# A routed feed-forward stage: the fifth sweep over the experts replaced by a table of late groups

## The chip, the cores and the metric

The kernel runs on one core of a Trainium2 chip. The metric is the device time of one execution in microseconds, the median of several runs. The engines are TensorE (PE in the profile, with its weight loads as PEld), VectorE (DVE), ScalarE (ACT), GpSimd (POOL) and SyncE (SP). Each works through its own instruction list in order and waits on semaphores for the others. SP, ACT and POOL also issue DMA transfers, each on a queue of its own.

## The reference

Three blocks, each behind a layer norm and added to the residual `x` of 8 x 512 tokens of 128 numbers: a feed-forward block with routed experts, a recurrent block, and the same feed-forward block again. The change touches only the two feed-forward blocks, called stage 0 and stage 1 here:

```python
def _ffn(x, w1, b1, w2, b2):
    return jax.nn.gelu(x @ w1 + b1, approximate=False) @ w2 + b2
probs = jax.nn.softmax(x_flat @ Wr.T, axis=-1)             # T = 4096 tokens, E = 8
topk_scores, topk_experts = jax.lax.top_k(probs, 2)
cap = max(int(1.25 * (T * 2 / E)), 4)                      # 1280 rows
for e in range(E):
    elig = (topk_experts == e).any(-1) & ~fallback
    pos = jnp.cumsum(elig) - 1
    kept, overflow = elig & (pos < cap), elig & (pos >= cap)
    # kept rows go through expert e, weighted by the score
    # an overflowing token drops all experts and takes the fallback FFN
    y_flat = jnp.where(overflow[:, None], y_fb, y_flat)
    fallback = fallback | overflow
```

Each token goes to two experts of 128 -> 512 -> 128. An expert takes at most 1280 rows. Followed on the inputs that `setup_inputs` draws, the router sends the experts 951, 1001, 978, 1056, 1157, 962, 1172 and 915 tokens in stage 0, and nothing overflows. In stage 1 the counts are 804, 803, 918, 1494, 1406, 758, 1125 and 884, and 282 tokens end in the fallback.

## The kernel before

A feed-forward stage first routes: DVE picks two experts per token and, with counting matmuls on PE, a slot for each. POOL scatters the normalised rows to their slots in `slot_rows`, an array in DRAM with 1280 rows for each expert and 2816 fallback rows behind them. A compile-time list of 40 groups of 256 rows (`NG = GPE * E`) then runs in five sweeps over the eight experts: group n belongs to expert n % 8, sweep n // 8.

One group passes through five engines. SP loads the 256 rows (`xg`, L414). PE turns them (`turn`, L1186). DVE splits the turned rows into two fp32r parts (`take_x`, L925 and L927). PE multiplies with the split first weights, three fp32r matmuls for each of four 128-column chunks (`up`, L1199 to L1201). ACT applies gelu (L649). PE multiplies with the second weights in plain fp32 (`down`, L1210). DVE adds the bias (`take_y`, L947). ACT stores the 256 result rows (`store_y`, L616) and, when an earlier store has landed, counts `progress` up (`stored`, L620). All weights stay in SBUF: `w_hi`, `w_lo` and `w_two` of the eight experts and `w_fb` of the fallback.

PE's order is `turn(n + 2)`, `up(n + 1)`, `down(n)`. SP loads group n once the result of group n - 4 has been taken:

```python
if n >= AHEAD:
    sp.wait_ge(q.y_ready, n - AHEAD + 1)
```

At group 32 (`LAST`) every engine reads the count of fallback rows into a register (`value_load`) and runs as many fallback groups as it asks for (`fallback`, `fb_group`): none in stage 0, two in stage 1. A fallback group has no overlap with a neighbour: load, turn, copy, four plain fp32 matmuls with `w_fb` (L1221), gelu (L635), `down` (L1225), bias, store (L638).

POOL gathers each token's two result rows back (L511), 512 tokens at a time: for block b it waits until `progress` has reached `need[b]`, which DVE works out from the counts in `finish_route` (L903 to L917, ahead of the groups). DVE adds the rows to the residual with the router's weights: `take` in stage 0 (with the statistics of the next norm), `join_out` in stage 1 (L988). Two of these calls stand inside the loop, after groups 34 and 36 (`EARLY`); the others come in the recurrent block (stage 0) or behind the loop (stage 1). In stage 0, after group 37, ACT loads another function table, works out the deviations of blocks 0 and 1 and loads the gelu table again (L662 to L665). SP writes the result out block by block behind stage 1 (L419).

## Time and profile before

| | |
|---|---|
| runs | 605.56 us median of 3 (603.11 to 606.71) |
| the profiled execution | 602.78 us, its span 600.9 us |
| PE busy | 473.7 us (79%), weight loads 397.9 us (66%) |
| DVE, ACT, POOL busy | 331.1 us (55%), 294.4 us (49%), 265.1 us (44%) |
| groups of stage 0 | y results from 69.65 to 208.06 us |
| groups of stage 1 | last y result at 568.84 us |
| TensorE clock granted | 0.925 of full speed over the span |

How to read it: times are from the start of the span. A row of a timeline gives start, duration, engine, line, operation, output and inputs, how many instructions were merged, and in brackets how long the engine had been idle and what released it. SPq and ACTq are DMA issues of SP and ACT. In a window row, PEclk is the granted clock as a share of full speed. A plain fp32 matmul shows as two instructions of PE. A y result here is the row of L947, the last step of a group on DVE before its store.

### The profile page before, as it was taken

The page shows a single profiled execution, that of the slowest core. Times are in us where ns is not written, and L with a number is a line of the kernel's source. Part 1 is how long each engine was busy: PE and PEld are TensorE (multiplying, and loading weights), DVE is VectorE, ACT ScalarE, POOL GpSimd, SP SyncE. Part 2 cuts the span into 40 slices and gives each one's busy share as a digit, 9 for nine tenths or more (in the row PEclk, how much of TensorE's full clock was granted, in tenths as well). Part 3 has the DMA queues.
Part 4 walks back from the last instruction along what each step waited for, and adds up shares of the span by engine and source line. Part 5 has one row for each costly group of instructions (what it writes and reads, how often), then busy time and mean ns, then how long its engine had stood idle before and what let it go on. Part 6 is the DMA issues. An engine that isn't in the chain of part 4 may idle for free.

```text
span 600.9 us, 9546 instructions
## 1 busy us (share of the span) xinstructions
PE 473.7 (79%) x3135; PEld 397.9 (66%) x3142; DVE 331.1 (55%) x982; ACT 294.4 (49%) x610; POOL 265.1 (44%) x306
## 2 busy tenths in 40 slices
PE   0660999999999799999999847517999999979800
PEld 0660899999998644554545437407999999959800
DVE  4576553333335419999999997673323333314552
ACT  2551344444444588888889765303444444434300
POOL 3057777777002705553100000767776627330274
PEclk9999999999999999999999966556999999999955
DMA  9995343434323301111000000113343434422342
GB/s 267 285 365 183 99 136 123 127 92 124 91 73 86 88 4 35 36 31 26 15 1 1 0 1 2 53 44 106 111 132 114 120 98 123 115 70 64 103 123 72
DMA packets 77362, 56.13 MB, mean 93 GB/s; under 512 B 7424, under 2 KB 70784, under 8 KB 77184
## 3 DMA queue, kind: packets, MB, share of 16 engines
q1 hardware_dynamic: 46816, 27.96, 15.7%
q0 software_dynamic: 8192, 16.79, 9.6%
q10 hardware_dynamic: 22304, 10.75, 6.0%
q8 instruction: 26, 0.43, 0.3%
q14 instruction: 24, 0.20, 0.1%
HBM read 27.56 MB, written 27.92 MB: 92 GB/s over the span
## 4 chain that ended last, share of the span: by engine, by line
PE 51%; DVE 22%; POOL 9%; issue 8%; DMA 5%; ACT 3%; POOLq 0%; DVEq 0%; SPq 0%; ACTq 0%
PE bank L1210 21%; POOL slot_rows L495 6%; PE bank L1199 6%; PE bank L1200 6%; PE bank L1201 6%; DVE x_res L988 3%; PE bank L1186 3%; DMA total<-slot_rows 2%; PE bank L1264 2%; DVE stats L759 2%; POOL sig_i L511 2%; DVE scan L1055 2%; PE bank L1282 2%; DMA seed<-slot_rows 2%; ACT xn L588 1%
## 5 line engine op out<-in xcount | busy, mean ns | idle before, releaser
L947 DVE TENSOR_TENSOR y_rot<-bank,r_sb 128x256 f32<-128x256 f32 x80 | 33.9, 424 | 165.9 <-PE bank L1210 165.9
L649 ACT ACTIVATE fgt<-bank,p_sb 128x256 f32<-128x256 f32 x160 | 63.0, 475 | 108.9 <-PE bank L1201 108.8
L511 POOL DMA_INDIRECT yg<-slot_rows,back x64 | 63.9, 998 | 96.1 <-DVE x_res L988 76.7
L649 ACT ACTIVATE cand<-bank,p_sb 128x256 f32<-128x256 f32 x160 | 63.0, 475 | 82.4 <-PE bank L1201 82.4
L1199 PE MATMUL bank<-x_hi,w_hi 128*128 128x256 f32 x320 | 98.5, 308 | 3.2 <-DVE x_lo L927 3.2
L495 POOL DMA_INDIRECT slot_rows<-xn,sure x40 | 39.7, 993 | 125.6 <-DVE sure L845 113.1
L1200 PE MATMUL bank<-x_lo,w_hi 128*128 128x256 f32 x320 | 91.2, 285 | 0.0
L1201 PE MATMUL bank<-x_hi,w_lo 128*128 128x256 f32 x320 | 91.0, 284 | 0.0
L1210 PE MATMUL bank<-w_two,fgt 128*128 128x128 f32 x640 | 78.0, 275 | 1.1 <-ACT fgt L649 1.1
L1210 PE MATMUL bank<-w_two,cand 128*128 128x128 f32 x640 | 78.0, 275 | 0.5 <-ACT cand L649 0.5
L1210 PEld LDWEIGHTS bank<-w_two,fgt 128*128 128x128 f32 x640 | 74.8, 192 | 1.3 <-issue 1.3
L1210 PEld LDWEIGHTS bank<-w_two,cand 128*128 128x128 f32 x640 | 74.8, 192 | 0.7 <-DVE y_rot L947 0.7
L1199 PEld LDWEIGHTS bank<-x_hi,w_hi 128*128 128x128 f32 x320 | 62.3, 195 | 4.3 <-DVE x_lo L927 3.8
L1200 PEld LDWEIGHTS bank<-x_lo,w_hi 128*128 128x128 f32 x320 | 63.0, 197 | 0.0
L1201 PEld LDWEIGHTS bank<-x_hi,w_lo 128*128 128x128 f32 x320 | 62.1, 194 | 0.0
L1264 PE MATMUL bank<-xnT,conv_up 128*128 128x512 f32 x128 | 58.0, 597 | 0.0
L1282 PE MATMUL bank<-act,gate_w 128*128 128x512 f32 x96 | 43.9, 593 | 0.1
L925 DVE CAST x_hi<-bank 128x256 fp32r<-128x256 f32 x80 | 33.3, 416 | 14.9 <-PE bank L1186 13.9
L1264 PEld LDWEIGHTS bank<-xnT,conv_up 128*128 128x128 f32 x128 | 23.6, 190 | 26.4 <-issue 26.4
L1186 PE MATMUL bank<-ident,total 128*128 128x128 f32 x80 | 17.5, 304 | 25.8 <-DMA total<-slot_rows 24.6
L927 DVE TENSOR_TENSOR x_lo<-bank,x_hi 128x256 fp32r<-128x256 f32 x80 | 34.0, 424 | 2.7
L1282 PEld LDWEIGHTS bank<-act,gate_w 128*128 128x128 f32 x96 | 17.6, 190 | 20.1 <-issue 17.3
(218 smaller groups left out, 814.1 us busy)
## 6 DMA issues: line engine op xcount, KB each, us to landing
slot_rows<-y_rot ACTq DMA_DIRECT2D x80, 128.0 KB, 2.7
slot_rows<-zeros SPq DMA_DIRECT2D x2, 2560.0 KB, 15.8
total<-slot_rows SPq DMA_DIRECT2D x40, 128.0 KB, 2.3
seed<-slot_rows SPq DMA_DIRECT2D x40, 128.0 KB, 2.4
x_res<-x SPq DMA_DIRECT2D x4, 512.0 KB, 6.4
w_two<-w_ffn SPq DMA_DIRECT2D x8, 256.0 KB, 9.2
out<-x_res SPq DMA_DIRECT2D x8, 256.0 KB, 2.3
slot_rows<-zeros SPq DMA_DIRECT2D x1, 1408.0 KB, 16.2
```

The costliest lines, as they stand in the source:

```text
L495: po.indirect_dma_start(out=slot_rows, out_offset=bass.IndirectOffsetOnAxis(ap=idx[:, i:i + 1], axis=0), in_=xn_all[i // TB][:, i % TB, :] ...
L511: po.indirect_dma_start(out=dst[:, t, :], out_offset=None, in_=slot_rows[0:NST * P, :], in_offset=bass.IndirectOffsetOnAxis(ap=back[:, k, ...
L649: ac.activation(hT[s][:, c, :], ps_h[s][c], ACT.Gelu, bias=p_sb[:, C_B1 + e * NI + c:C_B1 + e * NI + c + 1]).then_inc(q.gelu_done, 1)
L927: return dv.tensor_tensor(lo, x, hi, ALU.subtract)
L947: dv.tensor_tensor(y_sb[s], ps_y[s], b2[:, e * D:(e + 1) * D].unsqueeze(1).to_broadcast([P, GT, D]), ALU.add).then_inc(q.y_ready, 1)
L1186: ins = pe.transpose(ps_x[s][:, t * P:(t + 1) * P], xg[u][:, t, :], ident[:])
L1199: pe.matmul(ps_h[s][c], hi, x_hi[s][:], start=True, stop=False)
L1200: pe.matmul(ps_h[s][c], hi, x_lo[s][:], start=False, stop=False)
L1201: pe.matmul(ps_h[s][c], lo, x_hi[s][:], start=False, stop=True).then_inc(q.up_done, 1)
L1210: ins = pe.matmul(ps_y[s][:, t, :], hT[s][:, c, t * P:(t + 1) * P], w_two[e][:, c * D:(c + 1) * D], start=(c == 0), stop=(c == NI - 1))
L1264: pe.matmul(ps_c[c][:], conv_up[:, k, c * P:(c + 1) * P], xnT[s][:, k:k + S], start=(k == 0), stop=False)
L1282: pe.matmul(dst[:], gate_w[:, j, c, :], act[b % NACT][:, c, :], start=True, stop=True).then_inc(a_gate, 1)
```

## The change

The fifth sweep goes. The list is 32 fixed groups (`STATIC`, four sweeps) and three late groups (`N_LATE`). Which expert a late group serves and where its rows lie is read from a table that DVE makes from the counts (`plan_list`): first the experts with more than 1024 rows, in order, then the fallback rows. What is left beyond three groups is the rest (`rest_group`), run as the fallback groups were: in stage 0 at group 32, in stage 1 behind group 34. With the counts above, each stage has three late experts, stage 0 has no rest, and stage 1 has two rest groups, both of fallback rows.

The weights of late and rest groups are loaded by index: 512 KB of `w_ffn`, four columns of `par` and 128 numbers of `rows` for each, from SP. They land in the buffers of `ninp` and `drive` and in `w_fb`, which is not loaded at the start any more. Late groups use plain fp32 in `up` (as a fallback group did) with a copied `xT` in place of the two fp32r parts. Most of `finish_route` moves into the loop, after groups 6, 7 and 8. `take` and `join_out` of blocks 0 and 1 come after groups 24 and 32. The deviations of block 0 come after group 26, those of block 1 behind the last store of stage 0.

```diff
-NG = GPE * E
-LAST = NG - E
-EARLY = (LAST + 2, LAST + 4)
+STATIC = (GPE - 1) * E
+N_LATE = 3
+NG = STATIC + N_LATE
+JOINS = (STATIC - E, STATIC)
...
+        w_late = [*(v[:].rearrange("p c n -> p (c n)") for v in (ninp, drive)), w_fb[:]]
...
+                def load_weights(e, j, sem):
+                    sp.dma_start(w_late[j], w_ffn[bass.ds(e, 1)].rearrange("a p n -> (a p) n")).then_inc(sem, 16)
+                    sp.dma_start(b1_late[:, j, :], par[:, bass.ds(e * NI + C_B1, NI)]).then_inc(sem, 16)
+                    sp.dma_start(b2_late[:, j, :], rows[bass.ds(e * D + R_B2, D)].partition_broadcast(P)).then_inc(sem, 16)
+                def late_weights(j):
+                    e = sp.value_load(late_e[m][0:1, j:j + 1], min_val=0, max_val=E)
+                    load_weights(e, j, late_in[j])
+                def rest_group(g, u):
+                    j = rest_at(m, u)
+                    if isinstance(g, int):
+                        if m:
+                            sp.wait_ge(q.y_ready, STATIC + g + 1)
...
+                    e = sp.value_load(late_e[m][0:1, at], min_val=0, max_val=E)
+                    row = sp.value_load(late_row[m][0:1, at], min_val=0, max_val=(NST - GT) * P)
+                    sp.dma_start(xg_fb[u], slots_of(slot_rows, row, GS)).then_inc(q.fb_loaded[u], 16)
+                    load_weights(e, j, q.fb_loaded[u])
...
                 for n in range(NG):
-                    if n == LAST + 2:
+                    if n == STATIC - 4:
                         sp.wait_ge(landed, (m + 1) * NT)
...
+                        sp.wait_ge(late_known, m + 1)
+                        for j in range(N_LATE - 1 + m):
+                            late_weights(j)
+                    if m == 0 and n == STATIC + 2:
+                        rest_groups()
+                        late_weights(N_LATE - 1)
...
+                    if n < STATIC:
+                        e, tile = group(n)
+                        row = tile * P
+                    else:
+                        row = sp.value_load(late_row[m][0:1, n - STATIC:n - STATIC + 1], min_val=0, max_val=(NST - GT) * P)
+                    sp.dma_start(xg[n % XG], slots_of(slot_rows, row, GS)).then_inc(loaded[n % XG], 16)
+                if m:
+                    rest_groups()
...
             def store_y(m, n):
+                    row = ac.value_load(late_row[m][0:1, n - STATIC:n - STATIC + 1], min_val=0, max_val=(NST - GT) * P)
...
+                def rest_group(g, u):
+                    at = slice(N_LATE + g, N_LATE + g + 1) if isinstance(g, int) else bass.ds(g + N_LATE, 1)
+                    row = ac.value_load(late_row[m][0:1, at], min_val=0, max_val=(NST - GT) * P)
...
-                    if m == 0 and n == NG - 3:
+                    if m == 0 and n == JOINS[0] + 2:
                         ac.preload_act_table_set("natural_log_exp_and_others")
                         deviations(0)
-                        deviations(1)
                         ac.preload_act_table_set("gelu_and_others")
...
                 if m:
                     last_rows(m)
+                    rest_groups()
+                    ac.sem_inc(progress, 1)
...
             last_rows(0)
+            ac.preload_act_table_set("natural_log_exp_and_others")
+            deviations(1)
             ac.wait_ge(bias_made, NC_ * KSZ)
...
+                    if n == E - 2:
+                        plan_needs(m)
+                    if n == E - 1:
+                        plan_weights(m)
+                    if n == E:
+                        plan_list(m)
+                    if m == 0 and n == STATIC - 1:
+                        rest_groups()
+                    if n in JOINS:
+                        (join_out if m else take)(JOINS.index(n))
+                    if m == 0 and n == JOINS[0] + 3:
                         scale_x(0)
+                if m:
+                    rest_groups()
...
+                    if n >= STATIC:
+                        pe.wait_ge(late_in[n - STATIC], (m + 1) * 48)
...
+                        if n >= STATIC:
+                            pe.matmul(ps_h[s][c], w_late[n - STATIC][:, c * P:(c + 1) * P], xT[s][:], start=True, stop=True
+                                      ).then_inc(q.up_done, 1)
...
+                def rest_groups():
+                    pe.wait_ge(q.y_ready, NG if m else STATIC - 1)
+                    count = pe.value_load(rest[m][0:1, 0:1], min_val=0, max_val=REST_ROWS)
+                    fallback(pe, count, rest_group)
...
                 if m:
+                    rest_groups()
```

Three places in the order of instructions. The first is SP's list in stage 1 around the load of group 28 (`total` and `seed` are the row buffers of the groups, TENSOR_LOAD is the read of a register, `b_late` the two bias buffers). Before, with the last rows of sweep 4 and the fallback count:

```order
L406 TENSOR_LOAD fill
L406 ISA x2
L407 REGISTER_ALU
L414 DMA total<-slot_rows 128x2x128 x4
L414 DMA seed<-slot_rows 128x2x128 x4
L406 TENSOR_LOAD fill
L406 ISA x2
L407 REGISTER_ALU
L414 DMA total<-slot_rows 128x2x128 x2
```

Now, from the third set of late weights to the first late group:

```order
L426 TENSOR_LOAD late_e
L426 ISA x2
L421 ISA
L421 DMA w_fb<-w_ffn 128x1024
L422 ISA
L422 DMA b_late<-par 128x4
L423 ISA
L423 DMA b_late<-rows 128x128
L473 DMA seed<-slot_rows 128x2x128 x4
L472 TENSOR_LOAD late_row
L472 ISA x2
L473 ISA
```

Three such sets (two in stage 0) now stand between the loads of groups 27 and 28 on SP's queue, and each late load has a register read ahead of it.

The second is DVE's list at the start of the groups in stage 0. Before, the needs were worked out ahead of the first group (eight rows of it, and the first split):

```order
L904 TENSOR_SCALAR used<-used 128x64
L905 SCALAR_TENSOR_TENSOR group_of<-used,iota_e 128x64
L906 TENSOR_SCALAR used_last<-used 128x64
L907 TENSOR_TENSOR group_of<-group_of,used_last 128x64
L908 TENSOR_REDUCE need_f<-group_of 128x8
L909 TENSOR_SCALAR need_f<-need_f 128x8
L910 TENSOR_SCALAR need<-need_f 128x8
L912 TENSOR_SCALAR m<-gap_e 128x32
```

Now the same place in `plan_needs`, between the y result of group 6 and the rows of group 9:

```order
L984 TENSOR_SCALAR used<-used 128x64
L985 SCALAR_TENSOR_TENSOR group_of<-used,iota_e 128x64
L986 TENSOR_SCALAR used_last<-used 128x64
L987 TENSOR_SCALAR is_late<-used 128x8
L988 SCALAR_TENSOR_TENSOR late_upto<-ones_row,is_late 128x8
L989 SCALAR_TENSOR_TENSOR late_shift<-late_upto,is_late 128x8
L990 TENSOR_TENSOR late_shift<-late_shift,iota_e 128x8
L991 TENSOR_TENSOR used_last<-used_last,late_shift 128x64
L992 TENSOR_TENSOR group_of<-group_of,used_last 128x64
L993 TENSOR_REDUCE need_f<-group_of 128x8
L994 TENSOR_SCALAR need_f<-need_f 128x8
L995 TENSOR_SCALAR need<-need_f 128x8
```

They moved into the running pipeline, five more of them than before, and `plan_list` adds 13 after group 8.

The third is ACT's list at the end of stage 1. Before, the last gelu and the last two stores:

```order
L616 DMA slot_rows<-y_rot 128x2x128
L649 ACTIVATE fgt<-bank,p_sb 128x256 x4
L616 DMA slot_rows<-y_rot 128x2x128
L649 ACTIVATE cand<-bank,p_sb 128x256 x4
L616 DMA slot_rows<-y_rot 128x2x128 x2
```

Now, from the store of the last late group to the gelu of the first rest group:

```order
L683 TENSOR_LOAD late_row
L683 ISA x2
L685 ISA
L685 DMA slot_rows<-y_rot 128x2x128
L714 TENSOR_LOAD rest
L714 ISA x2
L384 COMPARE_AND_BRANCH
L702 TENSOR_LOAD late_row
L702 ISA x2
L706 ACTIVATE cand<-bank,b_late 128x256 x4
```

The rest groups moved from the middle of the list to its end, and ACT reaches them through two more register reads, behind its wait for the last store.

## Rows read from the trace of the kernel before

**Rows 1.** The page's chain that ended last: shares of the span by engine.

```profile
PE 51%; DVE 22%; POOL 9%; issue 8%; DMA 5%; ACT 3%; POOLq 0%; DVEq 0%; SPq 0%; ACTq 0%
```

**Rows 2.** Timeline of DVE, stage 0: y results of groups 31, 33, 34, 35, 39.

```profile
175.97 0.42 DVE L947 TENSOR_TENSOR y_rot<-bank,r_sb 128x256 f32<-128x256 f32 x1 [2.16 <-PE bank L1210]
...
183.42 0.42 DVE L947 TENSOR_TENSOR y_rot<-bank,r_sb 128x256 f32<-128x256 f32 x1 [2.29 <-PE bank L1210]
...
186.84 0.43 DVE L947 TENSOR_TENSOR y_rot<-bank,r_sb 128x256 f32<-128x256 f32 x1 [2.21 <-PE bank L1210]
...
191.67 0.41 DVE L947 TENSOR_TENSOR y_rot<-bank,r_sb 128x256 f32<-128x256 f32 x1
...
208.06 0.42 DVE L947 TENSOR_TENSOR y_rot<-bank,r_sb 128x256 f32<-128x256 f32 x1 [2.55 <-PE bank L1210]
```

**Rows 3.** Timeline of all engines, end of stage 0: PE behind ACT's tables, ACT's next steps.

```profile
203.02 2.02 PE L1210 MATMUL bank<-w_two,fgt 128*128 128x128 f32 x16 [1.13 <-ACT fgt L649]
...
210.93 1.28 ACT L727 ACT_TABLE_LOAD   x1 [4.27 <-DMA slot_rows<-y_rot]
...
215.28 0.69 ACT L681 ACTIVATE act<-bank,conv_bias 128x512 f32<-128x512 f32 x1 [0.83 <-PE bank L1266]
```

**Rows 4.** Timeline of PE, stage 1: first matmul of an fp32r `up`, and the `down` behind it.

```profile
546.09 0.36 PE L1199 MATMUL bank<-x_hi,w_hi 128*128 128x256 f32 x1
...
547.59 1.95 PE L1210 MATMUL bank<-w_two,cand 128*128 128x128 f32 x16
```

**Rows 5.** Timeline of DVE, stage 0: first and last of 13 small operations of `finish_route`.

```profile
53.92 0.19 DVE L904 TENSOR_SCALAR used<-used 128x64 int32<-128x64 int32 x1
...
56.47 0.19 DVE L917 SCALAR_TENSOR_TENSOR half_w<-over,m 128x32 f32<-128x32 f32 x1
```

**Rows 6.** Timeline, stage 1: a row load's issue, and the turn that needs it.

```profile
472.03 0.37 SPq L414 DMA_DIRECT2D total<-slot_rows  x1
...
474.75 0.38 PE L1186 MATMUL bank<-ident,total 128*128 128x128 f32 x2
```

**Rows 7.** The page's DMA issues: result stores and row loads (KB each, us to landing).

```profile
slot_rows<-y_rot ACTq DMA_DIRECT2D x80, 128.0 KB, 2.7
...
total<-slot_rows SPq DMA_DIRECT2D x40, 128.0 KB, 2.3
```

**Rows 8.** Timeline of SP: two issues in a row, and the slowest one.

```profile
35.01 12.07 SPq L385 DMA_DIRECT2D w_fb<-w_ffn  x1
...
522.05 0.94 SPq L396 DMA_DIRECT2D act<-slot_rows  x2
```

**Rows 9.** Timeline of DVE: behind a register read and branch, entering (388.49) and skipping (48.36).

```profile
48.36 0.18 DVE L879 TENSOR_SCALAR over<-live 128x32 f32<-128x32 bf16 x1 [1.53 <-issue]
...
388.49 0.18 DVE L870 TENSOR_TENSOR elig<-match_e,live 128x32 bf16<-128x32 bf16 x1 [0.76 <-DVE n_over L863]
```

**Rows 10.** Timeline, stage 1: from the y result of group 31 through both fallback groups.

```profile
528.31 0.42 DVE L947 TENSOR_TENSOR y_rot<-bank,r_sb 128x256 f32<-128x256 f32 x1 [2.21 <-PE bank L1210]
...
529.53 1.99 PE L1221 MATMUL bank<-act,w_fb 128*128 128x256 f32 x8 [1.04 <-DVE act L952]
...
530.70 1.70 ACT L635 ACTIVATE cand<-bank,p_sb 128x256 f32<-128x256 f32 x4 [3.13 <-PE bank L1221]
...
541.79 0.38 ACTq L638 DMA_DIRECT2D slot_rows<-act  x1
...
542.54 0.41 PE L1186 MATMUL bank<-ident,total 128*128 128x128 f32 x2 [1.24 <-DVE act L956]
```

**Rows 11.** Timeline, end of stage 1: the last y result, POOL's first gather of block 6.

```profile
568.84 0.42 DVE L947 TENSOR_TENSOR y_rot<-bank,r_sb 128x256 f32<-128x256 f32 x1 [1.36 <-PE bank L1210]
...
575.23 0.95 POOL L511 DMA_INDIRECT sig_i<-slot_rows,back  x1 [0.30 <-issue]
```

**Rows 12.** Windows, start of stage 1: PE busy (instructions) first, PEclk third from the end.

```profile
404.00:408.00 4.00, 0.00 (x0) 0.00 (x0) 2.88 (x16) 0.00 (x0) 3.09 (x4) 0.50 0.27 83
...
410.00:412.00 2.00, 2.00 (x11) 2.00 (x11) 0.85 (x2) 0.59 (x2) 1.70 (x2) 0.50 0.17 66
```

More of the change, by code:

```diff
@@ L147, in macaron @@
         first_free_s = sb("first_free_s", [P, E, SURE])
+        place = sb("place", [P, N_LIST, E])
+        minus_e = sb("minus_e", [P, E])
+        fb_row = sb("fb_row", [P, N_LIST])
+        is_late = sb("is_late", [P, E])
+        late_upto = sb("late_upto", [P, E])
+        late_shift = sb("late_shift", [P, E])
+        late_at = sb("late_at", [P, E])
+        in_list = sb("in_list", [P, N_LIST, E])
+        less = sb("less", [P, N_LIST])
+        last_f = sb("last_f", [P, 1])
+        fb_f = sb("fb_f", [P, 1])
+        rest_f = sb("rest_f", [P, 1])
+        row_a = sb("row_a", [P, N_LIST])
+        row_b = sb("row_b", [P, N_LIST])
+        late_e = [sb(f"late_e{m}", [P, N_LIST], I32) for m in range(2)]
+        late_row = [sb(f"late_row{m}", [P, N_LIST], I32) for m in range(2)]
+        b1_late = sb("b1_late", [P, N_LATE, NI])
+        b2_late = sb("b2_late", [P, N_LATE, D])
         most = sb("most", [P, 1])
@@ L917, in finish_route, with plan_list @@
                 dv.scalar_tensor_tensor(half_w[:, 0, :], over[:], 0.5, m3[:], ALU.mult, ALU.add).then_inc(need_ready, 1)
+            def plan_list(m):
+                step(dv.tensor_tensor(late_at[:], late_upto[:], is_late[:], ALU.mult))
+                step(dv.tensor_tensor(in_list[:], place[:], late_at[:].unsqueeze(1).to_broadcast([P, N_LIST, E]), ALU.is_equal))
+                step(dv.tensor_tensor(in_list[:], in_list[:], minus_e[:].unsqueeze(1).to_broadcast([P, N_LIST, E]), ALU.mult))
+                dv.tensor_scalar(last_f[:], late_upto[:, E - 1:E], -float(GS), None, ALU.mult)
+                step(dv.tensor_reduce(less[:], in_list[:], AX_X, ALU.add))
+                dv.tensor_scalar(late_e[m][:], less[:], float(E), None, ALU.add)
+                step(dv.tensor_tensor(row_a[:], fb_row[:], last_f[:].to_broadcast([P, N_LIST]), ALU.add))
+                step(dv.tensor_scalar(row_b[:], less[:], float(CAP), float(E * CAP + MANY), ALU.mult, ALU.add))
+                step(dv.tensor_tensor(row_b[:], row_b[:], row_a[:], ALU.subtract))
+                step(dv.scalar_tensor_tensor(row_b[:], less[:], 0.0, row_b[:], ALU.is_lt, ALU.mult))
+                dv.tensor_tensor(late_row[m][:], row_b[:], row_a[:], ALU.add)
+                step(dv.tensor_tensor(rest_f[:], fb_f[:], last_f[:], ALU.subtract))
+                dv.tensor_scalar(rest[m][:], rest_f[:], -float(N_LATE * GS), 0.0, ALU.add, ALU.max).then_inc(late_known, 1)
             def moe_stage(m):
@@ L1118, in _ @@
             moe_stage(1)
-            for b in range(len(EARLY), B):
+            for b in range(len(JOINS), B):
                 join_out(b)
@@ L1233, in moe_stage @@
                 for n in range(NG):
[L1234 to L1239 removed]
+                    if n == STATIC:
+                        pe.wait_ge(late_known, m + 1)
+                    if m == 0 and n == STATIC:
+                        rest_groups()
                     if n + 2 < NG:
```

134 lines of the change are left out of this document (75 added, 59 removed).

## The prediction

> **What bounds the kernel now.** I read the chain that ended last first: PE carries half of it, and POOL's 9% is mostly the scatter and the last gathers [rows 1]. In the feed-forward stages PE is the bound, so the timeline there is read as the distance from one y result to the next. The undisturbed step is 3.42 us (183.42 to 186.84) [rows 2]; DVE idles 2.2 us of each waiting for PE, which is the extra work that it can take per group for nothing. Row loads have far less room: a load issued at 472.03 lands 2.3 us later [rows 7], and PE wants it at 474.75 [rows 6], so coming more than 0.4 us late is already a stall. In stage 1 the end is not PE but POOL: blocks 6 and 7 hold fallback rows, the first of their 16 gathers starts at 575.23 [rows 11], and from there the span needs 25.7 us more to its end at 600.9.
>
> The sum is made against the profiled execution of 602.78 us (span 600.9); the median of the runs shown is 2.78 us above it, and I add that at the end. Half a per cent, some 3 us, is about what a measurement of this kernel can tell from no change.
>
> **Stage 0, from group 31 to the last y result.** Before: 175.97 to 208.06, 32.1 us for eight steps [rows 2]. After: three steps. The first two I keep as they were, 7.45 us together (175.97 to 183.42), since the register reads of the fallback count stand at the same place; the last as the last step now, 3.0 us (2.55 of waiting and 0.42). That is 10.4 us and removes 21.7. Of what went with the dropped steps, part comes back elsewhere:
> - `take` of block 0 delays a group by 1.4 us (186.84 to 191.67 is 4.8 us) [rows 2]. At group 24 it costs the same: +1.4. `take` of block 1 comes after the y result of group 32, when the rows of group 34 have been split already, so nobody waits for it: 0.
> - At the table switch PE waited 1.1 us [rows 3], and ACT had been waiting for block 1's statistics in between. With block 0 alone I take +0.2 (0 to 1).
> - A plain fp32 `up` took 2.0 us from its first matmul to the end of its last, some 1.84 of it until the next can follow [rows 10]; the twelve fp32r ones take 1.5 (546.09 to 547.59) [rows 4]. Three groups: +1.0 (0.5 to 1.5). `down` was plain fp32 already.
> - The moved DVE work: 13 operations took 2.74 us [rows 5], 0.21 each. `plan_needs` has 12, so 2.6 us; `plan_list` 13 with two wide ones, 2.8 us; `plan_weights` six, 1.3 us. Beyond the 2.2 us of cover that is 0.4 + 0.6 + 0: +1.0 (0 to 2). Nothing comes back from the front, where DVE was waiting for the first rows in both stages.
> - SP's queue. A register read and branch cost DVE 0.76 us [rows 9]; no row shows SP's own read, so it lies between 0 and that, and I take 0.7, as it is the same instructions. An issue takes 0.47 us (0.94 for two) [rows 8], with a register address perhaps more. A set of weights is one read and three issues: 2.1 us. Two sets behind the load of group 27 hold SP for 0.4 + 4.2 us; the load of group 28 is due one step, 3.4 us, after that of 27 and may be 0.4 late: +0.8, with 0.1 for the bytes ahead of it +0.9 (0 to 4). The third set, with the read of the rest count and three branches, stands ahead of the load of group 34: +1.3 (0 to 3). The read ahead of each late load, 0.7 less the 0.4 of room: +0.35, and the loads that follow share it. The weights themselves are asked for three groups or more ahead of their use: 0.
> - Behind the stage ACT loads one table more (1.28 us [rows 3]) and works out block 1's deviations, 0.6 us. The next thing that PE needs from ACT is the second half of block 0, at 215.28, where ACT had 0.83 us to spare [rows 3]: +1.1 (0 to 2).
>
> POOL's gathers of blocks 2 and 3 follow the two `take` calls and so move some ten and four groups earlier, among row loads; block 2 is wanted only well inside the recurrent block, so I cost this at nothing. Sum of stage 0: -21.7 + 1.4 + 0.2 + 1.0 + 1.0 + 0.9 + 1.3 + 0.35 + 1.1 = **-14.4 us**.
>
> **Stage 1, from group 31 to the end.** Before: 528.31 [rows 10] to 600.9, 72.6 us. After:
> - three steps, 3.4 + 3.4 + 1.8 (the last with 1.36 of waiting and 0.42 [rows 11]) = 8.6; plain fp32 +1.0; the moved DVE work +1.0. `join_out` is shorter than `take` by the statistics: 0.
> - SP: three sets, 0.4 + 6.3 us against 3.8: +3.0 (0 to 8). Late loads, two of them one behind the other: +0.7.
> - The rest groups, now exposed at the end. From the last y result 0.4 us until it is out; then ACT issues its store and waits 2.7 for it to land [rows 7], so 3.2 with the issue; then two register reads at 0.7, and the first gelu starts at 4.5. PE, which would have the first two chunks ready at 3.3 (0.4, a read of 0.7, and 2.2 for turn, copy and the two), is not the bound there: the new wait is ACT's. From the first gelu (530.70) to the last store (541.79) the two groups took 11.1 us [rows 10]; a register read between them +0.5; the store lands in 2.7. Behind the last group a branch is skipped: PE was turning rows again 0.75 us after the last fallback result (541.79 to 542.54) [rows 10]. Until POOL starts: 19.6 us (16 to 23). The weights of the rest groups are asked for at the y results of groups 32 and 33, some 6 us ahead of PE: 0 (to 2).
> - the same 16 gathers, adds and stores: 25.7 us. The adds of blocks 2 to 5 wait behind the rest groups on DVE, but end before block 6's rows land.
>
> A page of the Trainium skill bears on that skipped branch: Runtime: NRT & Kernel Launch, section Instruction fetch mechanics, says that a taken branch to code outside the window held on chip has to fetch that code first. Here DVE lost 1.53 us where it skipped a long body and 0.76 where it entered one [rows 9], which agrees. With 1.53 in place of 0.75 the gain would be 0.8 us smaller; I keep 0.75, from the row on the same code.
>
> Sum of stage 1: 8.6 + 1.0 + 1.0 + 3.0 + 0.7 + 19.6 + 25.7 = 59.6, **-13.0 us**. Together -27.4: 575.4 us for an execution like the profiled one, 578.2 for the median. I say **578 us**.
>
> **Rivals.**
> - *The cover is better than it looks.* Reads on SP and ACT cost next to nothing and the DVE work hides. Without the terms 0.9, 1.3, 0.35, 3.0, 0.7, twice 1.0, 1.1 and 1.7 for ACT's reads the gain is 11 us larger: 567 us. For it: the two kept steps, with the fallback's read on four engines, took only 0.6 us more than undisturbed ones [rows 2]. Against: row loads have 0.4 us of room [rows 6]. Chance 0.09.
> - *Sets are dearer, and the clock follows.* At 3.0 us a set the two stalls grow by 1.8 and 2.7, that of group 34 by 0.9, the rest groups by 1. PE then idles over 5 us in stage 1. At the start of stage 1, where PE had done nothing, the granted clock was 0.50, the lower level of 1.2 GHz, and the first groups ran at it [rows 12]; a step at half speed costs 3.4 us more. Together +10: 588 us. The Trainium skill (TensorE: Matmul & The Clock Gate, section Why this matters for your kernels) warns of idle gaps between bursts of matmuls for this reason, and by that rule the clock falls at group 28. The trace bears it out for the start of the stage. Chance 0.14.
> - *A fourth late group.* Were one more expert above 1024 rows, stage 0 would run a rest group with its load and weights exposed, some 12 us (half of the two rest groups above, and a landing): 590 us. The counts speak against it, the nearest being 1001 and 1056. Chance 0.02.
> - *Slower: the issue of an indexed load holds SP.* One issue of weights held SP for 12.07 us [rows 8], while a large fill was still ahead of it in the queue. If the three issues of a set, with register addresses, hold SP that long, each of the six sets on the way (two, one and three) costs 12 us in place of 2.1, and the row loads behind them wait: 578 + 6 x 9.9 = 637 us. It turns slower from 6.7 us a set (6 x 4.6 = 27.4). Against it: at group 28 only row loads of 128 KB are in the queue. Chance 0.03, and 0.02 for a price near 6.7 that leaves no difference.
>
> **The numbers.** The forecast itself, 571 to 585, has 0.70. Range: 567 to 589, down to the better cover and up to the dearer sets; the slower case and the tails of these two are left out. Faster 0.95, same 0.02, slower 0.03.
>
> **What would show it.** Right: 35 y results per stage; steps near 3.42 us but for groups 6 to 10 and 24 to 28; PE idle on a row load at group 28, about 1 us in stage 0 and 3 in stage 1; the first rest gelu held by ACT, not by PE; POOL's gathers of block 6 some 20 us after the last y result of stage 1 and 25.7 us before the end. Wrong: more than two rest groups, row loads late for several groups on end, or a gap ahead of the rest groups that is PE waiting for weights.

## The result and the profile after

| | before | after |
|---|---|---|
| median | 606.05 us (603.11 to 606.71, 4 runs) | 591.92 us (586.62 to 598.10, 4 runs) |
| ratio after / before | | 0.975 (95%: 0.972 to 0.979) |
| profiled execution, its span | 602.78 us, 600.9 us | 593.96 us, 592.2 us |
| mean granted clock | 0.925 | 0.900 |

The ratio leaves out the run of 598.10 us, which counts as slow. The change gains some 14 us, where 27.4 were forecast, and 591.9 lies outside the range of 567 to 589. The profiled execution is one of the longer ones of the changed kernel: it gains 8.7 us of span. Its chain that ended last has PE at 39% where it had 51% [rows 1], and 12% DMA:

```profile
PE 39%; DVE 23%; DMA 12%; POOL 11%; issue 9%; ACT 3%; SPq 3%; POOLq 0%; ACTq 0%; DVEq 0%
```

The y results give the ledger of that execution (all in us):

| stretch | before | after | change | forecast |
|---|---|---|---|---|
| start to first y result of stage 0 | 69.65 | 69.92 | +0.3 | 0 |
| stage 0, first to last y result | 138.41 | 131.10 | -7.3 | -15.5 |
| to the first y result of stage 1 | 209.31 | 210.23 | +0.9 | +1.1 |
| stage 1, first to last y result | 151.47 | 130.99 | -20.5 | -26.2 |
| to POOL's first gather of block 6 | 6.39 | 24.11 | +17.7 | +13.2 |
| from there to the end | 25.67 | 25.85 | +0.2 | 0 |

Of the 18.7 us that are missing, 18.4 lie in three stretches (stage 0, stage 1, and from there to block 6), and the rows show them at four places. In stage 0 the y results (timeline of DVE) that answer to [rows 2] are those of groups 24 to 26, 31, 32 and 34:

```profile
155.94 0.42 DVE L1054 TENSOR_TENSOR y_rot<-bank,r_sb 128x256 f32<-128x256 f32 x1 [2.22 <-PE bank L1331]
...
160.77 0.41 DVE L1054 TENSOR_TENSOR y_rot<-bank,r_sb 128x256 f32<-128x256 f32 x1
...
167.75 0.42 DVE L1054 TENSOR_TENSOR y_rot<-bank,r_sb 128x256 f32<-128x256 f32 x1 [3.90 <-PE bank L1331]
...
185.34 0.42 DVE L1054 TENSOR_TENSOR y_rot<-bank,r_sb 128x256 f32<-128x256 f32 x1 [3.02 <-PE bank L1331]
...
195.28 0.42 DVE L1054 TENSOR_TENSOR y_rot<-bank,b_late 128x256 f32<-128x256 f32 x1 [5.48 <-PE bank L1331]
...
201.02 0.42 DVE L1054 TENSOR_TENSOR y_rot<-bank,b_late 128x256 f32<-128x256 f32 x1 [1.29 <-PE bank L1331]
```

The first step, 4.83 us, is `take` as forecast. The next, 6.98 us, is the row load of group 28; the step to group 32, 9.94 us, is that of group 34. PE turns the rows of group n+2 ahead of finishing group n, so a late load shows two results earlier. The row load of group 28, behind two sets of weights (timeline of SP and PE):

```profile
157.79 0.42 SPq L473 DMA_DIRECT2D seed<-slot_rows  x1
...
162.48 0.44 PE L1301 MATMUL bank<-ident,seed 128*128 128x128 f32 x2 [3.14 <-DMA seed<-slot_rows]
```

The load of group 34 in the timeline of SP and PE:

```profile
179.20 0.38 SPq L473 DMA_DIRECT2D total<-slot_rows  x1
...
181.81 0.35 SPq L421 DMA_DIRECT2D w_fb<-w_ffn  x1
...
182.34 1.50 SPq L422 DMA_DIRECT2D b_late<-par  x1
...
184.03 0.33 SPq L423 DMA_DIRECT2D b_late<-rows  x1
...
185.19 0.39 SPq L473 DMA_DIRECT2D total<-slot_rows  x1
...
188.65 0.69 PE L1301 MATMUL bank<-ident,total 128*128 128x128 f32 x2 [3.35 <-DMA total<-slot_rows]
```

Between the loads of groups 33 and 34 SP reads the rest count, skips three branches, reads the expert, issues the set, one issue of which took 1.50 us, and reads the row: 6.0 us from issue to issue. PE waits 3.35 us. In stage 1 three sets stand ahead of group 28's rows:

```profile
495.74 0.37 SPq L473 DMA_DIRECT2D total<-slot_rows  x1
...
496.93 0.36 SPq L421 DMA_DIRECT2D ninp<-w_ffn  x1
...
499.10 0.33 SPq L421 DMA_DIRECT2D drive<-w_ffn  x1
...
501.25 0.33 SPq L421 DMA_DIRECT2D w_fb<-w_ffn  x1
...
503.57 0.44 SPq L473 DMA_DIRECT2D seed<-slot_rows  x1
...
509.06 0.69 PE L1301 MATMUL bank<-ident,seed 128*128 128x128 f32 x2 [6.57 <-DMA seed<-slot_rows]
...
512.11 3.31 PE L1331 MATMUL bank<-w_two,fgt 128*128 128x128 f32 x16
...
515.46 0.42 DVE L1054 TENSOR_TENSOR y_rot<-bank,r_sb 128x256 f32<-128x256 f32 x1 [4.78 <-PE bank L1331]
```

A set costs SP 2.17 us (496.93 to 499.10), as forecast. But the row load lands 5.5 us after its issue where it takes 2.3 [rows 7], and behind the wait `down` takes 3.31 us where it takes 1.95 [rows 4]. The windows of that stretch (PEclk, DMA share and GB/s are the last three columns) say why:

```profile
502.00:504.00 2.00, 0.49 (x5) 0.30 (x3) 0.92 (x3) 0.00 (x0) 1.39 (x3) 1.00 0.75 252
504.00:506.00 2.00, 0.00 (x0) 0.00 (x0) 0.00 (x0) 0.00 (x0) 1.70 (x2) 0.68 1.06 381
506.00:508.00 2.00, 0.00 (x0) 0.00 (x0) 0.00 (x0) 0.00 (x0) 1.39 (x3) 0.50 1.02 337
508.00:510.00 2.00, 0.94 (x5) 0.94 (x6) 0.21 (x1) 0.00 (x0) 1.61 (x2) 0.50 0.58 186
```

From 504 to 508 us the 16 DMA engines are busy all the time, at 381 and 337 GB/s, and the granted clock falls to its lower level while PE waits. The end of stage 1, from the last y result to POOL's first gather of block 6:

```profile
542.24 0.43 DVE L1054 TENSOR_TENSOR y_rot<-bank,b_late 128x256 f32<-128x256 f32 x1 [1.36 <-PE bank L1331]
...
549.00 1.57 ACT L706 ACTIVATE cand<-bank,b_late 128x256 f32<-128x256 f32 x4 [9.01 <-issue]
...
550.63 3.78 PE L1347 MATMUL bank<-ninp,cand 128*128 128x128 f32 x16 [4.21 <-ACT cand L706]
...
566.35 1.12 POOL L576 DMA_INDIRECT sig_i<-slot_rows,back  x1 [12.25 <-ACTq L745]
```

The first rest gelu comes 6.8 us behind the last result, 4.5 were forecast; PE waits 4.21 us for it and then runs at the lower clock. The chain that ended last shows what ACT waited for: the last store's landing, then the two register reads (L714, L702; rows are start, duration, what):

```profile
542.83 4.92 DMA slot_rows<-y_rot
...
547.85 0.28 ACTq L714
...
548.45 0.28 ACTq L702
...
549.00 1.58 ACT cand L706 x4
```

### The profile page after: what moved, and what is told of

It reads as the page before. It is cut to its first block, busy times and chain, and to the rows that moved or that the text cites. A ratio compares the mean times of both kernels' runs of the same rounds, so it can differ in the third digit from the quotient of the medians.

```text
span 592.2 us, 8931 instructions
## 1 busy us (share of the span) xinstructions
PE 455.2 (77%) x2811; PEld 376.0 (63%) x2818; DVE 322.7 (54%) x982; ACT 280.2 (47%) x572; POOL 265.4 (45%) x309
## 4 chain that ended last, share of the span: by engine, by line
PE 39%; DVE 23%; DMA 12%; POOL 11%; issue 9%; ACT 3%; SPq 3%; POOLq 0%; ACTq 0%; DVEq 0%
PE bank L1331 15%; POOL slot_rows L560 7%; PE bank L1319 4%; PE bank L1320 4%; PE bank L1321 4%; DMA seed<-slot_rows 4%; DMA total<-slot_rows 3%; DVE x_res L1103 2%; PE bank L1301 2%; POOL sig_i L576 2%; DMA slot_rows<-xn,sure 2%; DVE scan L1170 2%; DVE stats L837 2%; PE bank L1409 2%; PE bank L1315 2%
## 5 line engine op out<-in xcount | busy, mean ns | idle before, releaser
L725 ACT ACTIVATE fgt<-bank,p_sb 128x256 f32<-128x256 f32 x128 | 50.4, 475 | 100.8 <-PE bank L1321 100.8
L725 ACT ACTIVATE cand<-bank,p_sb 128x256 f32<-128x256 f32 x128 | 50.6, 475 | 67.9 <-PE bank L1321 67.9
L1319 PE MATMUL bank<-x_hi,w_hi 128*128 128x256 f32 x256 | 80.8, 316 | 1.2 <-DVE x_lo L1030 1.0
L1320 PE MATMUL bank<-x_lo,w_hi 128*128 128x256 f32 x256 | 75.0, 293 | 0.0
L1321 PE MATMUL bank<-x_hi,w_lo 128*128 128x256 f32 x256 | 75.0, 293 | 0.0
L1331 PE MATMUL bank<-w_two,fgt 128*128 128x128 f32 x512 | 64.6, 281 | 0.0
L1331 PEld LDWEIGHTS bank<-w_two,fgt 128*128 128x128 f32 x512 | 62.4, 198 | 0.0
L1331 PE MATMUL bank<-w_two,cand 128*128 128x128 f32 x512 | 62.3, 275 | 0.0
L1331 PEld LDWEIGHTS bank<-w_two,cand 128*128 128x128 f32 x512 | 60.0, 192 | 0.1
L653 ACT ACTIVATE xn<-x_res,nbias,rstd 128x128 f32<-128x128 f32 x64 | 26.3, 482 | 9.6 <-DVE nbias L851 7.0
L1409 PEld LDWEIGHTS bank<-act,gate_w 128*128 128x128 f32 x96 | 17.6, 190 | 20.1 <-issue 17.3
```

The lines of the kernel that those rows point to most:

```text
L725: ac.activation(hT[s][:, c, :], ps_h[s][c], ACT.Gelu, bias=bias).then_inc(q.gelu_done, 1)
L1319: pe.matmul(ps_h[s][c], hi, x_hi[s][:], start=True, stop=False)
L1320: pe.matmul(ps_h[s][c], hi, x_lo[s][:], start=False, stop=False)
L1321: pe.matmul(ps_h[s][c], lo, x_hi[s][:], start=False, stop=True).then_inc(q.up_done, 1)
L1331: ins = pe.matmul(ps_y[s][:, t, :], hT[s][:, c, t * P:(t + 1) * P], w[:, c * D:(c + 1) * D], start=(c == 0), stop=(c == NI - 1))
L1409: pe.matmul(dst[:], gate_w[:, j, c, :], act[b % NACT][:, c, :], start=True, stop=True).then_inc(a_gate, 1)
```

## The experiments

Each starts from the changed kernel. Steps are the distances of y results in the profile of the run.

| kernel | median us | ratio to before (95%) | stage 0: step to 26 | to 31 and 32 | stage 1: step to 26 | last y to block 6 |
|---|---|---|---|---|---|---|
| changed kernel | 591.9 | 0.975 (0.972-0.979) | 6.98 | 13.71 | 12.93 | 24.1 |
| e1 PE busy | 587.5 | 0.969 (0.965-0.973) | 5.49 | 11.61 | 12.32 | 24.9 |
| e2 row on ACT's queue | 585.8 | 0.969 (0.964-0.973) | 7.04 | 12.33 | 10.98 | 20.7 |
| e3 early rows | 573.9 | 0.946 (0.940-0.952) | 3.65 | 7.46 | 4.26 | 22.5 |
| e4 late reads | 586.0 | 0.972 (0.965-0.978) | 7.06 | 10.46 | 11.09 | 21.6 |
| e5 gathers held | 589.0 | 0.973 (0.969-0.977) | 7.18 | 10.93 | 11.18 | 26.1 |
| e6 biases out | 570.1 | 0.940 (0.937-0.944) | 3.80 | 8.61 | 10.56 | 14.3 |
| e7 spread sets | 577.1 | 0.952 (0.947-0.956) | 3.65 | 7.93 | 3.83 | 25.2 |
| e8 early and direct | 570.1 | 0.941 (0.938-0.945) | 3.65 | 7.46 | 4.61 | 19.2 |
| e9 plan in front | 587.8 | 0.971 (0.966-0.977) | 7.82 | 9.45 | 12.14 | 20.1 |
| e10 tiles last | 588.1 | 0.969 (0.965-0.974) | 8.19 | 12.25 | 11.99 | 23.7 |
| e11 PE busy for long | 587.1 | 0.968 (0.962-0.974) | 5.56 | 10.73 | 11.20 | 22.5 |
| e12 all parts | 568.9 | 0.938 (0.934-0.942) | 3.60 | 7.47 | 4.44 | 17.7 |

Rows of stalls that an edit left alone show how much these vary from one execution to the next: 9.5 to 13.7 us to groups 31 and 32, 11.1 to 12.9 at group 26 of stage 1. The intervals of the ratios of e1, e2, e4, e5, e9, e10 and e11 overlap with that of the changed kernel, so these runs are read by their rows.

**What the late rows wait for (e2, e5, e6).** In e2 ACT issues the load of group 28 in stage 1, and SP leaves it out:

```diff
  store_y(m, n - 1)
+ if m and n == STATIC - 7:
+     ac.wait_ge(landed, (m + 1) * NT)
+     ac.wait_ge(q.turned, STATIC - 4 - XG + 1)
+     tile = group(STATIC - 4)[1]
+     ac.dma_start(xg[(STATIC - 4) % XG], slots_of(slot_rows, tile * P, GS)).then_inc(loaded[(STATIC - 4) % XG], 16)
...
+ if m == 0 or n != STATIC - 4:      # in SP's loop
      sp.dma_start(xg[n % XG], ...)
```

> Edit: in stage 1 the row load of group 28 alone is issued by ScalarE on its own queue, behind the store of group 24's result; SP issues the three sets of weights as before. Theory A1 (the load waited behind the weights in SP's queue, and behind SP): it is issued at about 500 us, lands within 3 us, PE does not wait for it; the load of group 29 is then the first one behind the sets on SP's queue, issued about 503.6 and landed 5 us later, with a stall of about 3 us one step later. Steps at groups 26 and 27: about 4 and 6.5, together 10 to 11 where they are 16.4 now: 5 to 6 us less in all, about 586 us. Rival A2 (the 16 DMA engines are full with weights and gathers, whatever queue the rows are on): the load lands 5 us or more after its issue also from ScalarE's queue, the step at group 26 is 6 to 8 us with the clock falling, that at group 27 another 5 to 6, and the time is within 3 us of 592.

```profile
497.23 0.43 ACTq L733 DMA_DIRECT2D seed<-slot_rows  x1
...
504.81 0.69 PE L1307 MATMUL bank<-ident,seed 128*128 128x128 f32 x2 [5.16 <-DMA seed<-slot_rows]
```

```profile
500.00:502.00 2.00, 0.00 (x0) 0.00 (x0) 0.15 (x1) 0.00 (x0) 1.39 (x3) 1.00 1.04 360
502.00:504.00 2.00, 0.00 (x0) 0.00 (x0) 0.00 (x0) 0.00 (x0) 1.70 (x2) 0.71 1.06 385
```

The load went out at 497.2, on time and on the other queue, and PE still got its rows only at 504.8, 7.6 us later, with the engines full (timeline, then windows). So SP's queue is not what holds it: A2 has the landing right, and the steps at 26 and 27 are 11.0 and 3.4 us, without the stall that A1 put one group later. The time is what A1 gave (586), but not for its reason: in stage 1 up to the last result the run is 2.3 us shorter than the changed kernel (128.65 against 130.99; e4, which left that part alone, has 129.35), and the rest lies in the parts that the edit does not touch. The Trainium skill (DMA: Bandwidth & Descriptors, section Issuing engines are not separate DMA queues) says that transfers from SP, ACT and GpSimd all run on the same 16 engines and interleave, and that another issuer saves issue time alone; the trace agrees, with these 7.6 us.

e5 moves POOL's gathers of blocks 2 and 3 behind group 28:

```diff
  wait_rows(1, b)
+ if b in (2, 3):
+     po.wait_ge(progress, STATIC - 3 + NG + 1)
```

> Edit: in stage 1 POOL's gathers of blocks 2 and 3, which ran from 490 to 510 us beside the weights, wait until group 28's result is stored. Since the run before showed the row load late from another queue too, the question is what fills the DMA engines. Theory A2w (the weights: three sets of 576 KB, offered faster than they go): the row load of group 28 still lands 4.5 us or more after its issue and PE waits 5 us or more for it; time within 2 us of the changed kernel's. Rival A2g (the gathers, 64 KB every 1.25 us, are what is too much): it lands within 3.5 us, PE's wait falls below 4 us, and the time falls by 3 us or more.

```profile
496.69 0.40 SPq L473 DMA_DIRECT2D seed<-slot_rows  x1
...
500.97 0.69 PE L1303 MATMUL bank<-ident,seed 128*128 128x128 f32 x2 [5.32 <-DMA seed<-slot_rows]
```

PE waited 5.3 us for rows issued 4.3 us earlier, with no gather on its way and the engines' share at 0.94 and 0.99 (496 to 500 us): the weights fill the engines by themselves. A2g falls. A2w holds on PE's wait, not on its other bounds: it had put the landing at 4.5 us or more, and the time of 589.0 us, 2.9 below the changed kernel's, within 2. e6 makes a set one load; the two bias loads are left out, and late and rest groups use the fallback expert's biases, so its result is not the reference's:

```diff
  sp.dma_start(w_late[j], w_ffn[...]).then_inc(sem, 16)
- sp.dma_start(b1_late[:, j, :], par[...]).then_inc(sem, 16)
- sp.dma_start(b2_late[:, j, :], rows[...]).then_inc(sem, 16)
...
```

> Edit: a set of late weights is one load of 512 KB; the two small loads with it (2 KB in packets of 16 bytes, 64 KB in packets of 512 bytes) are left out, and the late and rest groups use the fallback expert's biases, so that part of the computation is changed. A set then holds SP for 1.1 us in place of 2.1. Theory A2w (bytes fill the engines; SP's hold only adds to it): the row load of group 28 in stage 1 is issued about 3 us sooner than now, but behind 1.5 MB that are still on their way, so it lands 4 to 6 us after its issue, and PE's wait falls from 6.6 to 3 or 4 us; time 4 to 6 us below the changed kernel. Rival A3 (the small packets are what makes a set slow): it lands within 3 us of its issue, no wait over 1 us is left at group 28, and the time falls by 8 us or more.

```profile
489.34 3.47 SPq L471 DMA_DIRECT2D seed<-slot_rows  x2
...
496.04 0.69 PE L1299 MATMUL bank<-ident,seed 128*128 128x128 f32 x2 [4.11 <-DMA seed<-slot_rows]
```

The load goes out on time (489.34) and its rows come 6.7 us later (4 to 6 expected), behind 1.5 MB: bytes, not small packets, and the wait of 4.1 us is the part that is left when SP's hold is shorter by half. The time of 570 us does not tell what it seems to: there was one rest group in place of two (14.3 us to block 6 in place of 20 to 26), presumably since stage 1's router worked on what other biases had made in stage 0.

**Whether the stalls are the loss (e3, e7).** e3 asks for rows earlier (first diff), e7 spreads the sets (second; the third set of stage 0 comes behind its last row load):

```diff
+ ahead = AHEAD if n < STATIC - 6 else AHEAD + 3
  if n >= AHEAD:
-     sp.wait_ge(q.y_ready, n - AHEAD + 1)
+     sp.wait_ge(q.y_ready, n - ahead + 1)
```

```diff
- if n == STATIC - 4:
+ if n == STATIC - 6:
      sp.wait_ge(landed, (m + 1) * NT)
      sp.wait_ge(late_known, m + 1)
-     for j in range(N_LATE - 1 + m):
-         late_weights(j)
- if m == 0 and n == STATIC + 2:
-     rest_groups()
-     late_weights(N_LATE - 1)
+ if STATIC - 6 <= n < STATIC - 4 + m:
+     late_weights(n - STATIC + 6)
...
+ if m == 0:                        # behind the loop over n
+     rest_groups()
+     late_weights(N_LATE - 1)
```

> Edit: from group 26 on, a row load waits for the result seven groups back in place of four, so that it is issued some 10 us earlier. Theory A (the three stalls of 3.3, 3.5 and 6.6 us are row loads that come too late, with the low clock behind them): all three vanish, the steps at group 26 are 3.5 to 4.5 us in both stages, the step to group 32 of stage 0 is 4 to 5 us: 3 + 5 + 8.5 = 16 to 17 us less, about 575 us. Rival B (the waits move on: late weights or another engine's wait takes their place): the steps shorten by half of that or less, 583 us or more, and PE's longest wait there names another releaser.

> Edit: one set of weights each is issued ahead of the row loads of groups 26, 27 (both stages) and 28 (stage 1), in place of all of them ahead of group 28; in stage 0 the third set and the read of the rest count come behind the last row load. Theory A2w: per step of 3.43 us the engines are then asked for one set, one row load, one store and, in stage 1, three gathers, some 1.0 MB or 290 GB/s, less than the 360 to 380 GB/s that they moved when full, and SP is held for less than a step; so no row load is over 1 us late, the steps at groups 24 to 26 stay below 4.8 us, and the time comes to 573 to 577 us. Rival A4 (any set delays the row load behind it by its own 2 to 3 us): each of the two, or three, row loads is 1.5 to 2 us late, the time 580 to 584 us.

Both came out as theory A (A2w) had it, at 573.9 us and, on the upper edge, 577.1 us, and the three stalls are gone from the table. In e3 the weights, their bytes and SP's work are all still there; the rows are only asked for three steps, some 10 us, earlier. Group 28's load of stage 1 (timeline of SP and PE) goes out 5.8 us ahead of its turn, where [rows 6] has 2.7, and the short wait there is for ACT, not for the rows:

```profile
488.33 0.39 SPq L474 DMA_DIRECT2D seed<-slot_rows  x1
...
494.11 0.44 PE L1302 MATMUL bank<-ident,seed 128*128 128x128 f32 x2 [1.27 <-ACT fgt L726]
```

**The clock's part (e1, e11).** PE fills its waits with small matmuls that nothing needs:

```diff
+ for t in range(fill_with):       # in turn(n), ahead of the wait for the rows
+     pe.transpose(ps_x[s][:, 0:P], ident[:], ident[:])
```

> Edit: ahead of the waits for the rows of group 28 (both stages) and of group 34 (stage 0) TensorE turns a constant tile (27, 15 and 15 small matmuls, some 5 and 3 us), into the bank that the rows will be turned into; nothing that it waits for comes sooner. Theory A (the clock is a cost of its own: behind each of the three stalls TensorE runs at the lower level): the rows land as late as before, but the granted clock stays at 1.00, the step at group 26 of stage 1 falls from 12.93 to about 10.4 us, that of stage 0 from 6.98 to 5.1, the step to group 32 of stage 0 from 9.94 to about 7.5: 6 to 7 us less in all, about 585 us. Rival B (the rows' lateness is all of the cost): steps unchanged within 0.5 us, 592 us.

> Edit: the first run again with fillings that last as long as the waits: 60 small matmuls ahead of group 28's rows in stage 1 (6.9 us), 30 in stage 0 ahead of groups 28 and 34 (3.4 us). In the first run the clock stayed at 1.00 over both waits of stage 0, but in stage 1 the filling ended 4.2 us ahead of the rows and the clock fell. Theory A (the clock's part of the stall is 1.5 to 2.5 us, on top of the wait): the granted clock is 1.00 over 496 to 512 us, the step at group 26 of stage 1 is 9 to 10.3 us where it was 10.6 to 12.9; time 583 to 586 us. Rival B: the clock stays at 1.00 and the step does not shorten below 10.6.

In e1 the filling of stage 1 ended 4.2 us ahead of the rows, the clock fell there and the step stayed at 12.3; in stage 0 the clock stayed at 1.00 and the step to 26 fell to 5.5. In e11 it stayed in stage 1 too (timeline, then windows):

```profile
498.79 6.71 PE L1301 MATMUL bank<-ident 128*128 128x128 f32 x60
506.49 0.44 PE L1306 MATMUL bank<-ident,seed 128*128 128x128 f32 x2 [0.98 <-DMA seed<-slot_rows]
```

```profile
504.00:506.00 2.00, 1.51 (x14) 1.26 (x12) 0.00 (x0) 0.00 (x0) 1.39 (x3) 1.00 0.71 229
506.00:508.00 2.00, 1.51 (x13) 1.51 (x14) 0.85 (x2) 0.26 (x1) 0.70 (x1) 1.00 0.27 74
```

The rows came 7.7 us late in this execution (498.79 to 506.49), later than in any other, so the step of 11.20 is above the 9 to 10.3 expected. It is the wait and 3.5 us, an undisturbed step. Where the clock fell, the step is the wait and 5.0 us (e4, 6.04 of 11.09) to 6.4 us (the changed kernel, 6.57 of 12.93). So the clock's part is 1.5 to 2.9 us a stall. Rival B's bound of 10.6 was no test, as the wait had grown; in stage 0, where the steps of both runs are 5.5 against 7.0 to 8.2, B falls. There the filling and the wait of e1 together are 3.40 us, the wait of the changed kernel 3.14, and the step is 1.5 us shorter. The times, 587.5 and 587.1 us, stayed above the 585 and the 583 to 586 that theory A gave, and in the profiled executions the rows of stage 1 came 7.3 and 7.7 us late where the changed kernel has 6.57.

**The rest groups (e4, e8).** In e4 the count is read ahead of the waits for the stores (first diff), and a rest group's row behind its gelus; in e8, with the early rows of e3, ACT goes from the issue of the last store straight to the rest groups (second), and SP waits for the stores and tells POOL:

```diff
  if m:
-     last_rows(m)
-     rest_groups()
+     store_y(m, NG - 1)
+     count = rest_count()
+     stored(m, NG - 2)
+     stored(m, NG - 1)
+     fallback(ac, count, rest_group)
```

```diff
  if m:
-     last_rows(m)
+     store_y(m, NG - 1)
      rest_groups()
```

> Edit: on ScalarE the count of the rest rows is read ahead of the waits for the last two stores, and the row of a rest group behind its gelus; branches and code stay. Theory A (the two register reads, some 0.7 us each, hold the first rest gelu of stage 1): it starts 1.4 us sooner, 5.4 us behind the last result where it is 6.8, and the time falls by 1.4 to 2 us, about 590. Rival B (the branch into the rest groups and the fetch of their code hold it): the gelu starts no more than 0.4 us sooner, 592 us. Either way PE waits over 2.5 us for it and its clock is low in both rest groups.

> Edit: the early row loads of the third run, and at the end of stage 1 ScalarE goes straight from the issue of the last store to the rest groups; SP, idle there, waits for the last two stores and tells POOL. Theory A (ScalarE's wait for the last store, made longer by the weights that go at the same time, holds the first rest gelu): it starts 3.5 to 4 us behind the last result in place of 7, the rest groups take 3 to 4 us less from the last result to POOL's first gather of block 6, and the time is 569 to 571 us. Rival B (TensorE's wait for the rest group's weights, or the clock, takes its place): the gelu comes sooner but the gathers of block 6 start no more than 1.5 us sooner, 572 us or more.

```profile
541.30 1.57 ACT L704 ACTIVATE cand<-bank,b_late 128x256 f32<-128x256 f32 x4 [7.41 <-DMA slot_rows<-y_rot]
```

In e4 the gelu comes 5.2 us behind the last result (536.14), 0.9 to 1.8 us sooner than in the runs that left it alone, and now its releaser is the store's landing, in the chain that ended last:

```profile
536.73 4.38 DMA slot_rows<-y_rot
```

The store lands 4.38 us behind its issue, where [rows 7] has 2.7, and the gelu follows 0.19 us behind the landing (541.11), so the branch costs no more than that. In the changed kernel it follows 1.25 us behind (547.75 to 549.00): the two reads held it by some 1.1 us, 1.4 were forecast. Theory A has the reads right; that the time of 586.0 us is below its 590 does not show more, as the stalls of the rows, which the edit left alone, are shorter here (table). In e8 the gelu comes 4.0 us behind the last result (timeline):

```profile
520.25 0.42 DVE L1061 TENSOR_TENSOR y_rot<-bank,b_late 128x256 f32<-128x256 f32 x1 [1.36 <-PE bank L1338]
...
524.28 0.84 ACT L710 ACTIVATE cand<-bank,b_late 128x256 f32<-128x256 f32 x2 [6.28 <-PE bank L1350]
...
539.43 1.03 POOL L580 DMA_INDIRECT sig_i<-slot_rows,back  x1 [6.50 <-ACTq L752]
```

PE is now what the gelu waits for, block 6 begins 19.2 us behind the last result, and the time is 570.1 us as theory A expected; the interval of its ratio overlaps with that of e3 alone, so here too the rows tell more than the time.

**The two small terms (e9, e10) and all parts (e12).** In e9 the planning leaves the loop:

```diff
  finish_route(m)
+ plan_needs(m)
+ plan_weights(m)
+ plan_list(m)
...
```

> Edit: the 31 planning operations of VectorE (needs, weights, list) are put back ahead of the loop. Theory A (VectorE has 5.7 us to spare ahead of the first rows, and in the loop the operations lengthen the steps to groups 7 to 11): those five steps fall from 18.9 to 19.0 us to about 17.4 in both stages, the first result comes 0 to 1.5 us later, 1.5 to 3 us less in all. Rival B (the front has no room for 6.7 us of operations): the first result comes 2 us or more later in each stage, and nothing is gained or the time grows.

> Edit: the new tiles are allocated last, so that all tiles of the kernel before lie where they lay. Every second undisturbed step was 3.38 us before (3.42 the others) and is 3.43 now. Theory L (the place of the tiles makes fp32r matmuls follow each other in 118 ns in place of 113): steps of 3.38 and 3.42 come back, 0.03 us a step, 1.5 to 2 us over both stages. Rival N (something else, the order of instructions or the chip): steps stay at 3.43.

> Edit: the early row loads, ScalarE's direct way to the rest groups, the planning ahead of the loop and the tiles in their old places, all in one. If the parts are independent: 570 us of the early loads and the direct way together, less what the runs beside this one give for the other two (1.5 to 3 and 1.5 to 2 us): 565 to 567 us. If the planning at the front delays the first rows, 569 us or more.

e9: in stage 0 the five steps to groups 7 to 11 fell from 19.0 to 17.7 us, in stage 1 only from 18.9 to 18.7. The first results come later: in e9 by 0.5 us (stage 0, 70.40) and 1.6 us (from stage 0's end to stage 1's first result, 211.8 against 210.2), in e12 by 0.8 and 1.5 us against e8 (211.2 against 209.8), while its ten planning steps are 1.6 us shorter than e8's. So moving the planning gains nothing, and neither theory held as put. e10 only moves the allocation of the new tiles to the end of the list, and the alternating steps of the kernel before are back (timeline of DVE, stage 0):

```profile
126.90 0.43 DVE L1054 TENSOR_TENSOR y_rot<-bank,r_sb 128x256 f32<-128x256 f32 x1 [2.21 <-PE bank L1331]
...
130.28 0.42 DVE L1054 TENSOR_TENSOR y_rot<-bank,r_sb 128x256 f32<-128x256 f32 x1 [2.17 <-PE bank L1331]
...
133.70 0.42 DVE L1054 TENSOR_TENSOR y_rot<-bank,r_sb 128x256 f32<-128x256 f32 x1 [2.21 <-PE bank L1331]
```

3.38 and 3.42 us, where the changed kernel has 3.43 twice: theory L, though too little for the times to show. e12, with all of it, is the fastest kernel here, 568.9 us; against e8 alone that is no measurable difference, and the 565 to 567 expected of independent parts was not reached.

## Why the prediction was wrong

**The step that failed first** is "with 0.1 for the bytes ahead of it" in the term of SP's queue. That term priced what holds SP, and SP's part was right: 2.17 us a set (2.1 forecast), 0.8 for the first read (0.7). What it left out is that two or three sets of 578 KB fill the 16 DMA engines (share 1.02 at 156 to 158 us and 0.8 from there to 162 in stage 0, over 1.0 in stage 1), so the row load behind them takes 4.7 us (stage 0: 157.79 to 162.48) or 5.5 us (stage 1) where 2.3 was assumed, and from ACT's queue as well (e2). **The second** is the clock, which stood only in a rival: 1.5 to 2.9 us behind each of the three long waits. Together the step that waits for group 28's rows cost 3.55 us over an undisturbed one in stage 0, where 1.1 was forecast for sets and table switch, and 9.5 in stage 1, where 3.0 was forecast: 9 of the missing 18.7 us.

**The third set** (+1.3) was mis-sized for the same reasons: the load of group 34 went out 6.0 us behind that of group 33, landed in 3.5, and the low clock followed. Its step is 9.94 us, 4.3 more than the 5.6 that the terms give (3.62 kept, +0.33, +1.3, +0.35).

**The rest groups** (19.6 us to POOL's gathers) took 24.1. The new wait is ACT's, as forecast, and the reads cost little less than was said. Two terms were too small: the store landed in 4.92 us, not 2.7, and behind PE's wait the groups ran at the lower clock (0.50 granted from 550 to 558 us), so that from the first gelu to the last store they took 14.5 us (549.00 to 563.47), not 11.6. e8 takes ACT's wait away and gets 19.2. PE itself had waited 1.27 us for the last load of the first rest set (543.47, `b_late<-rows`), a term put at 0 to 2 and a gap that the prediction names as a sign of being wrong; it did not hold the gelu here, and it is part of the 4.0 us in e8. That the rest weights on the same engines delay the store fits a DMA share of 1.09 at 546 to 548 us, and in e6, where one rest set was asked for in place of two, the last store landed about in time (chain that ended last):

```profile
529.67 2.88 DMA slot_rows<-y_rot
```

But e6 left out the biases as well, and no run took the weights away and left the two groups; that stays open.

**Smaller steps.** Right: 35 y results a stage, two rest groups, 4.83 us for `take`, 25.7 us of tail, +0.3 for a plain fp32 `up` (3.73 against 3.43 in e3), ACT behind the stage (+0.9 for +1.1). Mis-sized: the planning in the loop, +1.5 and +1.7 for +1.0 each; the table switch, +0.8 for +0.2 (the step to group 27 is 4.20 us in e8, where no row is late; in the changed kernel it is 3.42, the switch hides in the stall). Not foreseen: the place of the tiles, 0.03 us a step. The skipped branch: POOL's gather came 2.9 us behind the last rest store's issue (563.47 to 566.35), and such a store takes 1.8 us to land by the page's DMA issues; 1.1 us are left at most, between the 0.75 that was kept and the 1.53 of the other row.

**The rivals.** "Sets are dearer, and the clock follows" gave 588 us. Its clock came, but its price did not: a set held SP for 2.17 us, not 3.0, and the dear part was the DMA engines. The 590 us of a fourth late group are nearer in number only: both stages have 35 y results, and stage 0 no rest group. The slower rival fell, as no issue of a set took over 1.50 us.

## What to carry to other kernels

A load that must land in time has two prices: what its issuer does ahead of it, and what the DMA engines still have to move. Add up the bytes that are asked for in one step of the bound engine and set them against the highest rate that a window of the trace shows; if they come near, give the small urgent load room (earlier, e3) or the big one time (spread, e7); another queue did not help here (e2). And price a wait of PE by the wait and the slow work behind it.

## What the runs showed of the hardware

- With the engines' share from 0.94 to 1.09 over most of the wait (stage 1 of the changed kernel, e2, e5 and e6; up to 385 GB/s), a row load of 128 KB took 4.3 to 7.6 us in place of 2.3, from SP's queue and from ACT's alike.
- fp32r matmuls of 128x256 followed each other every 113 ns in every second group and 118 in the others in the kernel before and in e10; with the new tiles allocated ahead of `x_hi` and `x_lo`, about every 120 ns in all. Which tile's place does it was not tried.
- Behind its waits of 3.1 to 6.6 us for rows in the changed kernel PE ran most of the next `up` and `down` at a granted clock of 0.50, and small matmuls on a constant through the wait kept it at 1.00 (e11).
